# Attention on one core: a pair's softmax denominators go through four shared PSUM banks and are added up in SBUF, and maxima are dealt out by the length of a pair

**Profiler page.** How to read it: one execution, slowest core, us unless ns; L and a number is a source line. 1 busy time by engine, 2 the same in 40 slices (tenths; PEclk the granted TensorE clock), 3 DMA queues, 4 the chain that set the end, 5 groups by cost and what they waited for, 6 DMA issues and landing times. The chain is left out here.

```text
span 3430.7 us, 52769 instructions
## 1 busy us (share of the span) xinstructions
PE 3206.6 (93%) x18220; PEld 1946.1 (57%) x18220; DVE 2217.7 (65%) x5309; ACT 1516.8 (44%) x3153; POOL 2041.1 (59%) x1525
## 2 busy tenths in 40 slices
PE   7999998999999999999999999999999995699997
PEld 6888887444545455454555555545555541178886
DVE  5343433867777677676776767767777650368888
ACT  2222221355555555555556555555555553011111
POOL 0000002376676776777677777677676775069999
PEclk9999998899999999999999999999999997799999
DMA  4454545413223233232332323314323202354542
GB/s 181 174 190 177 190 177 177 96 45 92 73 78 91 64 82 79 67 94 67 88 73 57 94 70 85 90 48 98 76 67 91 55 30 71 134 176 162 178 166 89
DMA packets 245080, 359.53 MB, mean 105 GB/s; under 512 B 45236, under 2 KB 82100, under 8 KB 244328
## 3 DMA queue, kind: packets, MB, share of 16 engines
q1 hardware_dynamic: 244840, 356.48, 34.8%
HBM read 219.00 MB, written 134.75 MB: 103 GB/s over the span
## 5 line engine op out<-in xcount | busy, mean ns | idle before, releaser
L823 ACT ACTIVATE probs<-ps_scores 128x512 f32<-128x512 f32 (+3 forms) x2560 | 1217.8, 542 | 979.6 <-PE ps_scores L874 967.7
L681 POOL TENSOR_TENSOR probs<-probs 128x1024 f32<-128x1024 f32 (+2 forms) x640 | 1228.7, 1940 | 508.6 <-PE ps_top L925 508.6
L732 DVE TENSOR_REDUCE maxima<-ps_side 128x1 f32<-128x512 f32 x1536 | 997.2, 682 | 357.1 <-PE ps_side L891 356.8
L891 PE MATMUL ps_side<-k_stack,q_stack 96*128 96x512 f32 (+3 forms) x2560 | 1025.1, 408 | 79.5 <-DVE later_v L757 26.0
L874 PE MATMUL ps_scores<-q_stack,k_stack 98*128 98x512 f32 (+3 forms) x2560 | 972.8, 390 | 7.7 <-ACT probs L823 6.4
L891 PEld LDWEIGHTS ps_side<-k_stack,q_stack 96*128 96x128 f32 x2560 | 490.4, 192 | 369.1 <-DVE maxima L732 150.1
L874 PEld LDWEIGHTS ps_scores<-q_stack,k_stack 98*128 98x128 f32 x2560 | 484.4, 190 | 350.0 <-issue 217.0
L729 DVE CUSTOM_DVE_ANT_0 ps_side<-ps_side,mask_qk 128x128 f32<-128x128 f32 (+3 forms) x1024 | 493.8, 495 | 143.0 <-PE ps_side L891 142.0
L925 PE MATMUL ps_top<-probs,v_in 128*32 128x512 f32 (+3 forms) x5120 | 541.2, 541 | 0.0
L936 PE MATMUL ps_bottom<-probs,ones 128*32 128x512 f32 (+1 forms) x2560 | 308.2, 554 | 3.3 <-POOL probs L681 3.3
L151 POOL TENSOR_TENSOR var_eps<-moments,eps 128x4 f32<-128x4 f32 x16 | 3.2, 200 | 498.3 <-DVE moments L178 498.3
(11 more groups left out here) (159 smaller groups left out, 3601.2 us busy)
## 6 DMA issues: line engine op xcount, KB each, us to landing
qk_scr<-qk_out SPq DMA_DIRECT2D x128, 512.0 KB, 2.8
q_stack<-qk_scr SPq DMA_DIRECT2D x192, 256.0 KB, 5.2
k_stack<-qk_scr SPq DMA_DIRECT2D x192, 256.0 KB, 4.6
x_in<-in_L_attn_x SPq DMA_DIRECT2D x32, 1024.0 KB, 9.7
att_scr<-att_out SPq DMA_DIRECT2D x64, 512.0 KB, 2.7
attT<-att_scr SPq DMA_DIRECT2D x32, 1024.0 KB, 8.0
v_scr<-v_out SPq DMA_DIRECT2D x64, 256.0 KB, 2.0
v_in<-v_scr SPq DMA_DIRECT2D x16, 1024.0 KB, 5.8
```

Of the source, the lines that this page charges most:

```text
L681: pool.tensor_tensor(probs[:, one, hs, w0:CH], probs[:, one, hs, w0:CH], probs[:, other, hs, w0:CH], ALU.add).then_inc(pair_summed, 1)
L732: nc.vector.tensor_reduce(to, scores, AX.X, ALU.max).then_inc(side_read, 1)
L823: nc.scalar.activation(probs[:, probs_buffer(p, half), h, w0:CH], ps_scores[:, n % BANKS, w0:CH], ACT.Exp, scale=SCALE).then_inc(probs_rea ...
L891: nc.tensor.matmul(ps_side[:, u.bank, 0:width], q_stack[0:QK_ROWS, c, h, tb * P:(tb + 1) * P], k_stack[0:QK_ROWS, par, h, sc * CH:sc * CH ...
```

**Starting point.**

| what | value |
|---|---|
| measured time, median of 3 | 3429.11 us (3427.25 to 3435.11) |
| the profiled execution's own time, and its span | 3432.47 us, 3430.7 us |
| busy over the span: TensorE, VectorE, ScalarE, GpSimd | 3206.6, 2217.7, 1516.8, 2041.1 us |
| 1500 to 2000 us (attention): the same four | 478.69, 357.83, 286.56, 361.56 us |
| granted TensorE clock there, DMA share | 1.00, 0.31 |

**Task.**

```python
def _L0_attn_ref(x, Wq, Wk, Wv, Wo):             # x: 4 x 2048 x 512, 16 heads of 32
    q = (x @ Wq).reshape(B, T, H, Dh)            # k, v likewise
    ...
    scores = jnp.einsum('bthd,bshd->bhts', q, k)
    mask = jnp.tril(jnp.ones((T, T), dtype=scores.dtype))
    scores = scores * mask                       # later keys count with score 0
    attn = jax.nn.softmax(scores / T ** 0.5, axis=-1)
    out = jnp.einsum('bhts,bshd->bthd', attn, v).reshape(B, T, H * Dh)
    return out @ Wo
...
x = x + _L0_attn_ref(_layernorm(x, axis=-1), ...)
x = x + _L0_ffn_ref(_layernorm(x, axis=-1), ...)  # one thought vector per sequence, 4 steps, gated
```

**Modification.** The bank of `ps_bottom` becomes a fourth side bank. A pair's denominators are a side use of their own ("sum"), written whole by each pair and added by VectorE to `bottom` in SBUF. The part of later keys is no longer a 512 wide multiplication by GpSimd from `weight0`: `weight0` is packed by DMA, multiplied as 128x16, and added to the packed denominators. Maxima are dealt out by `passes`, an estimate of each pair's time, and not before the step's q is loaded. The spread of a step, and the exponential that reads it, stand ahead of the step's first pair; behind moves to a pair's end, turn to its middle, and side uses stand before the scores of their spot.

```diff
@@ side_plan @@
-SIDES = 3
+SIDES = 4
...
+def passes(starts):
+
+    return [sum(RT * min(CH, (RT * (c + 1) - j) * P) * (3 - j % 2) for j in (2 * q, 2 * q + 1)) // CH + 2 - 3 * (q == 1)
+            for c in [s % TC for s in range(len(starts) - 1)] for q in range(PAIRS_OF[c])]
+
...
+    weights = passes(starts)
+    weighed = [sum(weights[:p]) for p in range(pairs + 1)]
...
-    done = [due[0]]
+    done, exact = [due[0]], due[0]
     for p in range(pairs):
-        rate = max([-(-(due[q] - done[-1]) // (q - p)) for q in range(p + 1, pairs + 1) if due[q] > done[-1]], default=0)
-        done.append(min(behind[-1], done[-1] + rate))
+        rate = max([(due[q] - exact) / (weighed[q] - weighed[p]) for q in range(p + 1, pairs + 1)])
+        loaded = max(s for s in range(steps) if s < TC or starts[s - TC + 1] + 2 <= p)
+        exact = min(behind[loaded + 1], exact + max(0, rate) * weights[p])
+        done.append(math.ceil(exact - 1e-6))
...
+    start.append(use("spread", 0))
     plan = []
     for p in range(pairs):
-        spots = [[] for _ in range(2 * HG)]
+        spots = [[] for _ in range(2 * HG + 2)]
...
-        first = [s for s in range(steps) if starts[s] == p]
+        first = [s for s in range(steps) if starts[s] == p + 1]
...
         for q in range(2 * HG):
-            if q == 0:
-                spots[q] += [use("spread", s) for s in first]
-            if q == 1:
-                spots[q] += [use("behind", s) for s in second]
-            if q == 2:
+            if q == HG:
                 spots[q] += [use("turn", s) for s in turns]
             spots[q] += [use("tile", *step_of(done[p] + x)) for x in range(n * q // (2 * HG), n * (q + 1) // (2 * HG))]
+        spots[2 * HG] += [use("spread", s) for s in first] + [use("behind", s) for s in second]
+        if p >= 2:
+            spots[2 * HG + 1].append(use("sum", max(s for s in range(steps) if starts[s] <= p - 2), p - 2))
         plan.append(spots)
+    plan.append([[use("sum", steps - 1, p)] for p in (pairs - 2, pairs - 1)])
...
@@ GpSimd @@
             def count_later(s):
-                c = s % TC
-                pool.wait_ge(weight0_ready, s + 1)
-                if s >= 2:
-                    pool.wait_ge(bottom_read, s - 1)
-                pool.tensor_tensor(later_n[:, s % 2], weight0[:, s % 2], count[:, c * CH:(c + 1) * CH], ALU.mult)\
-                    .then_inc(later_n_ready, 1)
+
+                pool.wait_ge(weight_packed, 16 * HG * (s + 1))
+                if s:
+                    pool.wait_ge(packed_sum_ready, s)
+                pool.tensor_tensor(packed_later[:, :], packed_weight[:, :], count[:, s % TC], ALU.mult)\
+                    .then_inc(packed_later_ready, 1)
...
@@ VectorE @@
+            def add_sums(u):
+
+                s, p = u.step, u.tile
+                w0 = slot(p, 0)[4]
+                dve.wait_ge(side_ready, u.number + 1)
+                if p == starts[s]:
+                    if s >= 2:
+                        dve.wait_ge(packed_loaded, 16 * HG * (s - 1))
+                    done = nc.vector.tensor_copy(bottom[:, s % 2], ps_side[:, u.bank])
+                else:
+                    dve.wait_ge(bottom_read, p)
+                    done = nc.vector.tensor_tensor(bottom[:, s % 2, w0:CH], ps_side[:, u.bank, w0:CH], bottom[:, s % 2, w0:CH], ALU.add)
+                done.then_inc(bottom_read, 1)
+
...
-            def read_bottom(s):
-                dve.wait_ge(bottoms_done, starts[s + 1])
-                dve.wait_ge(later_n_ready, s + 1)
-                if s:
-                    dve.wait_ge(packed_loaded, 16 * HG * s)
-                nc.vector.tensor_tensor(bottom[:, :], ps_bottom[:, :], later_n[:, s % 2], ALU.add).then_inc(bottom_read, 1)
-
             def invert(s):
                 dve.wait_ge(packed_loaded, 16 * HG * (s + 1))
+                dve.wait_ge(packed_later_ready, s + 1)
+                nc.vector.tensor_tensor(packed_sum[:, :], packed[:, :], packed_later[:, :], ALU.add).then_inc(packed_sum_ready, 1)
...
@@ ScalarE @@
                     exps(p, q // HG, q % HG)
-                    if q == 1:
-                        for s in begun(p, 0):
-                            weight(s)
+                    if q == 2 * HG - 1:
+                        for u in plan[p][2 * HG]:
+                            if u.kind == "spread":
+                                weight(u.step)
...
@@ TensorE @@
-            def bottoms(p):
-                s, _, _, j, w0 = slot(p, 0)
-                if j == 0 and s:
-                    pe.wait_ge(bottom_read, s)
+            def bottoms(u):
+
+                p = u.tile
+                w0 = slot(p, 0)[4]
+                wait_bank(u)
                 pe.wait_ge(pair_summed, 2 * p + 2)
                 for h in range(HG):
-                    rows = slice(h * DH, (h + 1) * DH)
-                    last = nc.tensor.matmul(ps_bottom[rows, w0:CH], ones[:, 0:DH], probs[:, probs_buffer(p, 0), h, w0:CH],
-                                            start=(j == 0), stop=(p == last_pair(s)))
-                last.then_inc(bottoms_done, 1)
+                    last = nc.tensor.matmul(ps_side[h * DH:(h + 1) * DH, u.bank, w0:CH], ones[:, :],
+                                            probs[:, probs_buffer(p, 0), h, w0:CH], start=True, stop=True)
+                last.then_inc(side_ready, 1)
...
                 for q in range(2 * HG):
-                    take_scores(p, q // HG, q % HG)
                     for u in plan[p][q]:
                         use_side(u)
+                    take_scores(p, q // HG, q % HG)
+                for u in plan[p][2 * HG]:
+                    use_side(u)
                 if p >= 1:
                     tops(p - 1, 0)
                     tops(p - 1, 1)
-                if p >= 2:
-                    bottoms(p - 2)
+                for u in plan[p][2 * HG + 1]:
+                    bottoms(u)
```

More of the change, by code:

```diff
@@ L3 @@
 from concourse.alu_op_type import AluOpType as ALU
+import math
 from contextlib import ExitStack
@@ L377, in use @@
         counts[0] += 1
-        counts[1] += kind != "spread"
+        counts[1] += kind not in ("spread", "sum")
         return u
@@ L431, in attend @@
     BEHINDS = {u.step: u for u in USES if u.kind == "behind"}
+    SUMS = {u.tile: u for u in USES if u.kind == "sum"}
     SPREADS = {u.step: u for u in USES if u.kind == "spread"}
@@ L472, in attend @@
         later_v = sb("later_v", [P, CH])
-        later_n = sb("later_n", [P, 2, CH])
-        count = sb("count", [P, T])
         top = sb("top", [P, 2, CH])
-        bottom = sb("bottom", [P, CH])
+        bottom = sb("bottom", [P, 2, CH])
         packed = sb("packed", [P, CH // DH])
+        packed_weight = sb("packed_weight", [P, CH // DH])
+        packed_later = sb("packed_later", [P, CH // DH])
+        packed_sum = sb("packed_sum", [P, CH // DH])
+        count_i = sb("count_i", [P, TC, CH // DH], mybir.dt.int32)
+        count = sb("count", [P, TC, CH // DH])
         packed_inv = sb("packed_inv", [P, CH // DH])
@@ L487, in attend @@
         pick = sb("pick", [P, P], F32R)
-        ones = sb("ones", [P, P])
+        ones = sb("ones", [P, DH])
         ident = sb("ident2", [P, P])
@@ L494, in attend @@
         ps_top = pb("ps_top", [P, CH])
-        ps_bottom = pb("ps_bottom", [P, CH])
         ps_side = pb("ps_side", [P, SIDES, CH])
@@ L502, in attend @@
         scores_ready, probs_ready, probs_selected = sem("scores_ready"), sem("probs_ready"), sem("probs_selected")
-        tops_done, pair_summed, bottoms_done = sem("tops_done"), sem("pair_summed"), sem("bottoms_done")
+        tops_done, pair_summed = sem("tops_done"), sem("pair_summed")
         side_ready, side_read, weight0_ready = sem("side_ready"), sem("side_read"), sem("weight0_ready")
         neg_max_ready, nm_hi_ready, nm_stored = sem("neg_max_ready"), sem("nm_hi_ready"), sem("nm_stored")
-        later_n_ready = sem("later_n_ready")
+        weight_packed, packed_later_ready = sem("weight_packed"), sem("packed_later_ready")
         top_read, bottom_read, packed_loaded = sem("top_read"), sem("bottom_read"), sem("packed_loaded")
+        packed_sum_ready = sem("packed_sum_ready")
         packed_inv_ready, inv_stored, inverse_loaded = sem("packed_inv_ready"), sem("inv_stored"), sem("inverse_loaded")
@@ L549, in max_rows, with pack_weight @@
                                  nm[:, :].bitcast(F32)).then_inc(nm_stored, 16)
+            def pack_weight(s):
+                sp.wait_ge(weight0_ready, s + 1)
+                if s:
+                    sp.wait_ge(packed_later_ready, s)
+                for h in range(HG):
+                    sp.dma_start(packed_weight[h * DH:(h + 1) * DH, :], weight0[h * DH:h * DH + 1, s % 2])\
+                        .then_inc(weight_packed, 16)
             def pack(s):
-                sp.wait_ge(bottom_read, s + 1)
+                sp.wait_ge(bottom_read, starts[s + 1])
+                if s:
+                    sp.wait_ge(packed_sum_ready, s)
```

(64 more changed lines are left out.)

**Effect.** New time over old: 0.9745, so faster.

The changed kernel took 3343.09 us (median of 4; 3340.66 to 3347.19) beside 3431.05 us for the kernel before on the same chip: ratio 0.9745, interval 0.9728 to 0.9762, 88 us less. The profiled execution has a span of 3340.3 us. Everything lies in attention: its last denominators start at 2785.6 us instead of 2876.5 us.

The account below looks back on a forecast made before the run. By busy shares TensorE bounds attention, with VectorE pacing narrow diagonal pairs. Recovering 117 us of weight-load idling and 40 us behind weight, less 40 us of added VectorE reading, nets 117 us: 3310 us, between 3215 and 3400.

Parts of the forecast that it names:

- the largest term: In attention, half of the 233 us that weight loads idled behind VectorE was taken as recovered: 117 us.
- the price of the denominators: VectorE's 320 denominator reads in attention: 204 us less 44 us for the old read, 160 us or 0.5 us a pair.
- the 233 us that weight loads idled behind VectorE: Weight loads in attention idle 138.6 + 45.7 us for VectorE's side bank reads and 48.8 us for later_v.
- the prediction's sentence on the other side: In attention VectorE's in-order reads pace most pairs and a denominator holds a bank until its turn: 3469 us; slower 0.10.
- A wide pair's TensorE work hides its maxima; a narrow pair's can't: In attention, 8 maxima a pair, 5.5 us of VectorE, are hidden in wide pairs; in narrow diagonal pairs VectorE paces.
- The early spread, 40 us forecast: Asking for the spread before a step begins removes TensorE's 47 us of waits behind ScalarE's weight; 40 us counted.
- VectorE's added reading, a quarter of 160 us forecast as time: Where VectorE still paces attention, a quarter of its added 160 us of denominator reading returns as time: 40 us.

**Why the prediction held, and which of its reasons did not.**

**The main cause is the exchange of banks: the bank that gathered the denominators became a fourth side bank.** Without the fourth bank nothing of the gain is left: with three side banks and nothing else undone, the changed kernel took 3490.1 us, 147 us more, and more than the kernel before. But the denominators now pass through the side banks, and that counts against it. By itself the exchange (with the packing of the later keys' part and the moved places of uses, which weren't tried apart) took 3394.2 us, 38 us less than the kernel before. The other 50 of the 88 us come from the early spread and the new dealing, and most of them only together: on top of the exchange the early spread alone gave some 15 us (3375.4 us), the dealing alone nothing (3396.2 us), both 50.

In one order of steps from the kernel before, the gain is: early spread -20 us, denominators through three shared banks +82, the fourth bank -114, the new dealing -36; together -88, the measured change. The step of +82 includes the packing and the moved places. Another order gives other shares, as the figures above show. The 114 us at an even dealing of maxima (3494.7 us with three banks, 3375.4 with four) and the 147 us at the new one differ in part by the time that TensorE spent at its lower clock.

**How the bank works.** A maximum's tile with a score takes TensorE 0.47 us; VectorE's read of it takes 0.68 us, and in a run of reads one starts some 0.60 us after the other. In a run of maxima TensorE gets ahead of VectorE, and catching up is for the end of the pair, when TensorE makes v products and denominators for some 2.7 us (1806.51 to 1809.22 us in the trace after). How far it can get ahead is the number of banks. With three, weight loads for maxima waited 229.3 us (698 times) in 1900 us of attention for the reads of unmasked maxima; with four and nothing else changed, 86.6 us (237 times). In one pair's timeline with three banks the fourth tile after the denominators came late and the next followed at 0.60 us instead of 0.47. The waits are measured; that the pair's end is where VectorE catches up is read from timelines and wasn't shown by a run. The Trainium skill, Perfetto Trace Analysis, Optimization Strategy, says that a gap repeating on the engine that should be saturated can mean too few buffers in PSUM; these runs agree, though the gap shows on the weight loads more than on the matmuls.

**Time and direction.** 3310 us were forecast, between 3215 and 3400, and 3343 measured: the right side, with a gain of 88 us where 119 were forecast. That it came out this near is in part luck, since two errors in the sum worked against each other, as the next paragraph says.

**The step that failed: the largest term, and the price of the denominators.** The sum took half of the 233 us that weight loads idled behind VectorE as recovered, 117 us, without saying how much the bank and how much the dealing would give. In the kernel after, the same waits still come to 191 us: 42 us fewer, not 117 (side uses now stand ahead of the scores, so part of the waiting may be booked to other rows). So the row didn't measure what the change was worth. And the denominators' own use of the banks, for which the sum had only VectorE's reading time, took 82 us first; the fourth bank and the dealing together then gave some 150 us (3494.7 us with three banks and the even dealing, against 3343.1). Their net 68 us stands beside 77 in the sum (117 less 40 for the reading), but not for the sum's reasons. The price had stood in the prediction's sentence on the other side (a denominator holds a bank until its turn) and, with three banks, was the real one.

**"A wide pair's TensorE work hides its maxima; a narrow pair's can't": half of it failed.** The half on narrow pairs held: with 3 to 5 maxima instead of 8, a step's last pair fell from 6.65 to 5.30 us. But the wide pairs, which got 9.17 on average instead of 8, had no room: with the new dealing alone in the kernel before they rose from 7.17 to 7.81 us, and the kernel took 3469.0 us, 41 us more. More banks alone don't change that. With three banks and the early spread a maximum more costs a wide pair 0.50 us ((7.89 - 7.31) / 1.17), and one less saves a last pair 0.45 ((7.27 - 5.47) / 4); with four banks and the spread in its old place it is 0.28 ((7.48 - 7.15) / 1.17) and 0.26 ((6.38 - 5.35) / 4). In neither case does the dealing gain anything (3490.1 against 3494.7 us, 3396.2 against 3394.2).

**What the dealing is good for: it makes room for the early spread.** Only with four banks and the early spread did the dealing pay, 32 to 36 us (3343.1 against 3375.4 us). The early spread is made in the last pair of the step ahead. With 8 maxima there, moving it made last pairs 0.70 us longer (6.38 to 7.08); with 3 to 5 maxima, 0.05 (5.35 to 5.40). Over 64 steps that is some 42 us, near the 35 by which the two changes together gain more than each by itself. About 15 us of it (ten times 1.5) came by way of the clock: in ten of the fourteen last pairs of two-pair steps in 1900 us, with 8 maxima and the early spread, TensorE worked at the pace of VectorE's reads and its granted clock then fell to 1.2 GHz for 3.4 us; those pairs took 9.62 to 9.91 us, the other four 8.28. In the changed kernel such a pair took 6.00 us and the clock stayed at 2.4 GHz. The prediction had neither the room nor the clock.

**The early spread, 40 us forecast.** Right in kind: the 47 us of waiting behind ScalarE's weight are gone. Put back in the changed kernel, the late spread costs 51 us by the ratios; early in the kernel before, it gains 20, and beside four banks with the even dealing some 15. It is worth its forecast only where the pair that now makes it has few maxima.

**VectorE's added reading, a quarter of 160 us forecast as time.** Nearly right: with the additions cut to 16 columns, 115 us of VectorE less, the kernel took 3322.2 us, 21 us less, so 18% of the reading is on the path. VectorE went from 72% to 80% busy (358 to 402 us in 500) and that fitted.

**What stays open.** The packing of the later keys' part and the moved places of uses are in every run with denominators in the side banks, so their own share isn't known. In the changed kernel VectorE waits about 1.1 us a pair for the denominators. Making one maximum's tile between v products and denominators filled that, yet the kernel took 3410.4 us, 64 us more by the ratios, as TensorE spent 0.55 us on a tile that otherwise takes 0.23. Whether the wait costs time isn't settled.

**What to carry to other kernels.**

Where two engines share a ring of buffers and the one that fills goes faster in bursts, look for what another buffer is worth in the waits of the weight loads (229.3 us with three banks here, 86.6 with four), not in the matmuls' busy share. Before moving work from short stages to long ones, check that the long ones have room: here moved work cost about as much there as it saved (0.50 against 0.45 us a maximum with three banks, 0.28 against 0.26 with four), and paid only when something else took the room that it left. A freed bank is worth what it gives the ring less what its old user now takes from it: here 114 us against 82. And compare the granted clock before a difference of 1% is put down to one edit: here about 15 us of a difference of 32 to 36 came by way of the lower clock.

**What the runs showed of the hardware.**

A single matmul with 128 columns of weights between two groups of float32 products that use 32 is dear: the starts of the two groups lay 2.25 us apart instead of 1.74 in the mean, 0.5 us for a matmul that takes 0.23 us among its like. The Trainium skill, TensorEngine Tiling (Array Packing), Key Properties, says that changing the tiling mode drains TensorE; this agrees with the trace, though no row shows the drain itself.

In the kernel with four banks, the early spread and 8 maxima to a pair, TensorE's granted clock fell from 2.4 to 1.2 GHz for 3.4 us in ten of fourteen narrow pairs, after TensorE had waited for VectorE's reads there. A fall made the pair about 1.5 us longer (9.62 to 9.91 us, 8.28 without).

An addition on VectorE from PSUM cost 692 ns at 512 columns, 425 at 256 and 175 at 16, so the short ones are mostly fixed cost: shrinking 256 additions to a 32nd or 16th of their width took away 72% of their time.
